# One layer of a graph network with experts on one core: turns, statistics and GpSimd's divisions re-placed in the dense net, ramps and weight casts moved in the routing

**Profile.** The page is one execution under the profiler, slowest core; times in us unless marked ns, Lnnn a source line. Parts: engine busy times, 40 slices in busy tenths (PEclk is TensorE's granted clock), DMA queues, the critical chain, the costliest instruction groups (busy, mean ns, idle before and its releaser), DMA issues. The chain is left out here.

```text
span 1186.9 us, 29888 instructions
## 1 busy us (share of the span) xinstructions
PE 939.2 (79%) x8268; PEld 797.2 (67%) x8269; DVE 814.8 (69%) x1797; ACT 667.8 (56%) x1853; POOL 655.7 (55%) x629
## 2 busy tenths in 40 slices
PE   5718888888776876777768999923599999999993
PEld 3506677777555655555558999922498999899882
DVE  5538777676777866777869887688689555555551
ACT  4536677676576665555655666662477445544541
POOL 2057777777677776775773000020667767765631
PEclk9859999999899898988988999965699999999997
DMA  5445555555555565654500000048575323322324
GB/s 162 134 127 156 160 151 158 150 159 157 150 150 146 166 185 141 191 149 127 147 6 2 2 2 2 2 144 288 170 223 152 51 49 53 49 43 43 46 33 122
DMA packets 77014, 134.90 MB, mean 114 GB/s; under 512 B 15266, under 2 KB 47212, under 8 KB 76704
## 3 DMA queue, kind: packets, MB, share of 16 engines
q0 software_dynamic: 31360, 67.73, 24.3%
q1 hardware_dynamic: 42832, 62.91, 16.5%
q10 hardware_dynamic: 2688, 2.63, 0.7%
HBM read 114.94 MB, written 21.49 MB: 115 GB/s over the span
## 5 line engine op out<-in xcount | busy, mean ns | idle before, releaser
L749 POOL DMA_INDIRECT rows<-table,src_i x384 | 376.4, 980 | 142.8 <-issue 108.6
L1119 PE MATMUL ps_sum<-wx,sel 128*128 128x264 f32 x976 | 268.5, 422 | 84.9 <-DVE wx L823 84.4
L1119 PEld LDWEIGHTS ps_sum<-wx,sel 128*128 128x128 f32 x976 | 190.1, 205 | 131.7 <-DVE wx L823 101.3
L997 ACT ACTIVATE sel<-iota_n,dst_e 128x128 f32 x488 | 155.8, 392 | 191.7 <-PE ps_sum L1119 171.3
L823 DVE TENSOR_TENSOR wx<-rows,ps_am 128x1024 f32<-128x1024 f32 x122 | 148.4, 1216 | 42.4 <-ACT ps_am L1006 39.7
L1311 ACT ACTIVATE e_hf<-e_ps_h,e_b 128x256 f32<-128x256 f32 (+1 forms) x256 | 93.5, 448 | 133.0 <-PE e_ps_h L1257 132.7
L1257 PE MATMUL e_ps_h<-e_xh,w 128*128 128x256 bf16 (+1 forms) x1024 | 153.1, 263 | 3.3 <-DVE e_xl L1338 3.0
L1271 PE MATMUL e_ps_y<-w,e_hh 128*128 x896 | 148.6, 273 | 0.5 <-issue 0.2
L1961 POOL DMA_INDIRECT sums<-e_y,dest_i x56 | 95.0, 1696 | 80.9 <-DVE e_y L2030 68.9
L1271 PE MATMUL e_ps_y<-w,e_hl 128*128 x448 | 122.1, 273 | 0.0
L1343 DVE TENSOR_TENSOR e_hl<-e_hf,e_hh 128x1024 bf16<-128x1024 f32 (+1 forms) x64 | 69.8, 1091 | 70.2 <-ACT e_hh L1316 70.2
(11 more groups left out here) (408 smaller groups left out, 1905.9 us busy)
## 6 DMA issues: line engine op xcount, KB each, us to landing
dst_all<-dst_f SPq DMA_DIRECT2D x98, 256.0 KB
acc<-in_L_ffn_W_dram SPq DMA_DIRECT2D x14, 1024.0 KB, 5.5
rows<-table,src_i POOLq DMA_INDIRECT x392
tokens<-w SPq DMA_DIRECT2D x5, 640.0 KB, 3.2
sums<-acc SPq DMA_DIRECT2D x1, 3200.0 KB, 13.6
table<-agg SPq DMA_DIRECT2D x4, 660.0 KB, 4.2
acc<-in_x_dram SPq DMA_DIRECT2D x4, 640.0 KB, 8.5
keys<-in_L_gnn_ffn_w_dram ACTq DMA_DIRECT2D x2, 1024.0 KB, 7.0
```

The costliest lines, as they stand in the source:

```text
L749: nc.gpsimd.indirect_dma_start(rows[:, slot, j, :], None, k.table, bass.IndirectOffsetOnAxis(ap=k.src_i[:, j, g:g + 1], axis=0)).then_inc( ...
L997: m = nc.scalar.activation(sel[:, i % RING, j, :], k.iota_n[:, bass.ds(b * P, P)], ACT.Abs, scale=-1.0, bias=k.dst_e[:, j, bass.ds(g, 1)])
L1119: m = nc.tensor.matmul(ps_sum[i % 2][:], sel[:, s, j, :], wx[:, s, j, :], start=(j == 0), stop=(j == JG - 1))
```

**Timings so far.**

| | us |
|---|---|
| three runs | 1180.32, 1186.78, 1187.03 |
| median | 1186.78 |
| the profiled execution, its own time | 1188.69 |
| its span | 1186.9 |
| TensorE matmul busy | 939.2 (79%) |
| VectorE busy | 814.8 (69%) |
| ScalarE busy | 667.8 (56%) |
| GpSimd busy | 655.7 (55%) |
| dense net, first to last instruction | 605.2 to 778.6 |
| routing | 778.8 to 833.2 |
| experts | 833.4 to the end |

**Task.**

```python
# x: 3125 x 256; src, dst: 50000 edges, sorted by dst
xn = _layernorm(x, axis=-1)
x = x + _L0_gnn_ref(xn, edge_index, ...) + _L0_mix_ref(xn[None], ...)[0]
x = x + _L0_ffn_ref(_layernorm(x, axis=-1)[None], ...)[0]

# _L0_gnn_ref: attention over the edges (8 heads), then a dense net on every node
out = agg.reshape(N, HEADS * HEAD_DIM) + xn @ W_res + bias
out = layer_norm(out, ln2_g, ln2_b)
ff = gelu_tanh(out @ ffn_w1 + ffn_b1) @ ffn_w2 + ffn_b2        # 256 -> 1024 -> 256
return out + ff

# _L0_ffn_ref: 8 experts, the best 2 of each token
logits = xt @ Wr + br
top_p, top_idx = jax.lax.top_k(_softmax(logits), TOP_K)
weights = top_p / top_p.sum(axis=-1, keepdims=True)
xe = xn[None, :, :] * ln_g[:, None, :] + ln_b[:, None, :]
h = gelu(einsum('end,edh->enh', xe, W1) + b1)                   # 256 -> 1024
y = einsum('enh,ehd->end', h, W2) + b2                          # 1024 -> 256
out = (weights[:, :, None] * sel).sum(axis=1)                   # sel: y of the 2 chosen experts
```

**Modification.** Seven things change. In the dense net `turn(i + 1)` stands between the two halves of `up(i)` instead of ahead of them; the statistics (`spreads`) stand behind `split_h` instead of ahead of `split_x`, in the same steps; and GpSimd waits before each division until the turns have come far enough, two tiles a turn. In the routing ScalarE writes the two ramps `to_low` and `to_high` by broadcast copies where GpSimd wrote them with iota; the order of the weights (`order_weights`) stands behind the five sets of flags instead of ahead of the third; and the casts of weight units 2 to 4 move from the routing's ScalarE program to the first step of the experts'. In the graph stage the last group, which is partly filled, gathers only the three of its four blocks of 128 rows that have edges.

```diff
--- before.py
+++ after.py
@@ -43,6 +43,7 @@
 GROUPS = -(-E // EG)
 GFULL = E // EG
 GREST = E - GFULL * EG
+REST_READS = -(-GREST // P)
 ITEMS = GROUPS + TILES - 1
 RING = 3
 GRING = 4
@@ -733,7 +734,7 @@
             turn(0, 0, first=True)
             by_pairs(eng, 1, turns, turn)
             turn(turns, turns % 2, GROUPS % GRING)
-            landed((GROUPS - 1) % GRING, (GROUPS - 1) // GRING)
+            landed((GROUPS - 1) % GRING, (GROUPS - 1) // GRING, JG - REST_READS)
 
         @block.gpsimd
         def _(pool):
@@ -745,7 +746,7 @@
                 if g >= GRING:
                     pool.wait_ge(s_wx, (word >> (NEED_BITS * slot)) & ((1 << NEED_BITS) - 1))
                     pool.sem_inc(k.s_passed, 1)
-                for j in range(JG):
+                for j in range(JG if g < GFULL else REST_READS):
                     nc.gpsimd.indirect_dma_start(rows[:, slot, j, :], None, k.table, bass.IndirectOffsetOnAxis(
                         ap=k.src_i[:, j, g:g + 1], axis=0)).then_inc(s_row[slot], 16)
             pool.wait_ge(s_add, LAST_OF_FIRST)
@@ -758,11 +759,11 @@
             def spread(g, slot):
                 sp.dma_start(dst_all[:, slot, :], k.dst_f[bass.ds(g, 1), :].to_broadcast([P, EG])).then_inc(s_dst[slot], 16)
 
-            def landed(slot, turn):
+            def landed(slot, turn, missing=0):
 
                 sp.wait_ge(s_dst[slot], (turn + 1) * 16)
                 sp.sem_inc(s_dst_in, 1)
-                sp.wait_ge(s_row[slot], (turn + 1) * (16 * JG))
+                sp.wait_ge(s_row[slot], (turn + 1) * (16 * JG) - 16 * missing)
                 sp.sem_inc(s_rows_in, 1)
             groups(sp, s_turn_sp, spread, landed)
 
@@ -1201,7 +1202,7 @@
             sums(ITEMS - 1)
 
 
-def feed_forward(nc, sb, ps, sem, n, width, name, gelu, weights, b1, xin, landed, gain, words=None, head=3, ready=None, narrow_from=None, slots=None):
+def feed_forward(nc, sb, ps, sem, n, width, name, gelu, weights, b1, xin, landed, gain, words=None, head=3, ready=None, narrow_from=None, slots=None, turn_between=False):
 
 
 
@@ -1274,8 +1275,11 @@
 
     def pe_program(pe):
         def step(i, par, own, last):
-            turn(pe, i + 1, 1 - par)
-            up(pe, i, par, own)
+            if turn_between:
+                up(pe, i, par, own, lambda: turn(pe, i + 1, 1 - par))
+            else:
+                turn(pe, i + 1, 1 - par)
+                up(pe, i, par, own)
             down(pe, i - 1, 1 - par, last)
 
         def steps(i, par, count):
@@ -1442,7 +1446,7 @@
             if second and i >= 2:
                 turn_rows(pe, i - 2)
         f = feed_forward(nc, sb, ps, sem, TILES, 1, "g", ACT.Gelu_apprx_tanh, lambda eng, _: (w, w, w), lambda eng, _: b1, xin,
-                         landed, None, None, TILES - 2, ready)
+                         landed, None, None, TILES - 2, ready, turn_between=True)
         f.ident = k.ident[:]
         batches = ((MINE, TAIL), (TAIL, 16), (16, TILES))
         spreads_at = (3, 7, 13)
@@ -1451,6 +1455,7 @@
         def _(pool):
             pool.wait_ge(k.s_rden, 3)
             for i in range(TAIL, TILES):
+                pool.wait_ge(f.s_turned, 2 + (i - TAIL) // 2)
                 divided(nc, k, pool, i)
 
         @block.tensor
@@ -1542,8 +1547,9 @@
                 if i == 2:
                     dve.wait_ge(s_w2h, 1)
                     nc.vector.tensor_tensor(w.w2l[:], k.raw2, w.w2h[:], ALU.subtract).then_inc(s_w2l, 1)
+            def aside(i, half):
                 for c in range(len(batches)):
-                    if i == spreads_at[c]:
+                    if half == 1 and i + 2 == spreads_at[c]:
                         dve.wait_ge(k.s_rows, batches[c][1] - MINE)
                         spreads(c)
 
@@ -1562,7 +1568,7 @@
 
                 dve.wait_ge(f.s_y, i + 1)
                 nc.vector.bn_stats(k.acc_stats[:, i, :], k.acc[:, i, :])
-            f.dve(dve, before, leave)
+            f.dve(dve, before, leave, aside)
             finished(TILES - 1)
             dve.wait_ge(s_logit, TILES)
             nc.vector.tensor_copy(k.logit[:], ps_l[:])
@@ -1628,8 +1634,8 @@
         ps_inv = ps("r_ps_inv", [P, 2, SUBS])
         ps_c = ps("r_ps_c", [P, COLS])
 
-        s_small, s_iota, s_link, s_var, s_root, s_xn, s_shift, s_exp_in, s_exp, s_both, s_rank = (
-            sem(n) for n in ("r_small", "r_iota", "r_link", "r_var", "r_root", "r_xn", "r_shift",
+        s_ramp, s_iota, s_link, s_var, s_root, s_xn, s_shift, s_exp_in, s_exp, s_both, s_rank = (
+            sem(n) for n in ("r_ramp", "r_iota", "r_link", "r_var", "r_root", "r_xn", "r_shift",
                              "r_exp_in", "r_exp", "r_both", "r_rank"))
         s_flags, s_inv = sem("r_flags"), sem("r_inv")
         s_share = sem("r_share")
@@ -1641,7 +1647,7 @@
         @block.sync
         def _(sp):
             fetch(k, a, sp, 0)
-            sp.dma_start(br[:], row_on_all(a.e_br)).then_inc(s_small, 16)
+            sp.dma_start(br[:], row_on_all(a.e_br)).then_inc(s_const, 16)
 
             sp.dma_start(rows_c[0:EXP * HB, :], a.e_b1.rearrange("e (b p) -> (e b) p", p=P)).then_inc(s_const, 16)
             for n, v in enumerate((a.e_lng, a.e_lnb)):
@@ -1672,10 +1678,6 @@
             nc.gpsimd.iota(spare[:].rearrange("p (s two) -> p s two", two=4), pattern=[[0, SUBS // 4], [P, 4]],
                            base=SLOT_ROWS + P, channel_multiplier=1,
                            allow_small_or_imprecise_dtypes=True).then_inc(s_iota, 1)
-            nc.gpsimd.iota(to_low[:], pattern=[[1, P], [0, LIST]], base=0, channel_multiplier=0,
-                           allow_small_or_imprecise_dtypes=True).then_inc(s_iota, 1)
-            nc.gpsimd.iota(to_high[:], pattern=[[1, SUBS], [0, LIST]], base=0, channel_multiplier=0,
-                           allow_small_or_imprecise_dtypes=True).then_inc(s_iota, 1)
             nc.gpsimd.iota(number[:], pattern=[[1, TOPK * TILES]], base=1, channel_multiplier=0,
                            allow_small_or_imprecise_dtypes=True).then_inc(s_iota, 1)
             nc.gpsimd.memset(zero[:], 0.0).then_inc(s_iota, 1)
@@ -1690,6 +1692,9 @@
 
         @block.scalar
         def _(act):
+            act.wait_ge(s_iota, 1)
+            nc.scalar.copy(to_low[:], tile_no[:].unsqueeze(2).to_broadcast([P, P, LIST])).then_inc(s_ramp, 1)
+            nc.scalar.copy(to_high[:], tile_no[:, 0:SUBS].unsqueeze(2).to_broadcast([P, SUBS, LIST])).then_inc(s_ramp, 1)
             act.wait_ge(s_var, 1)
             nc.scalar.activation(root[:], root[:], ACT.Sqrt).then_inc(s_root, 1)
 
@@ -1702,12 +1707,10 @@
                                      bias=shift[:, i:i + 1]).then_inc(s_xn, 1)
             act.wait_ge(s_exp_in, 1)
             nc.scalar.activation(best[:, 2, :], best[:, 2, :], ACT.Exp).then_inc(s_exp, 1)
-            for u in range(AHEAD, AHEAD + SPARE_RAW):
-                high(nc, k, act, u)
 
         @block.tensor
         def _(pe):
-            pe.wait_ge(s_const, 16 * 3)
+            pe.wait_ge(s_const, 16 * 4)
             nc.tensor.transpose(ps_c[:], rows_c[:], k.ident[0:COLS, 0:COLS]).then_inc(s_cols, 1)
 
             pe.wait_ge(s_both, 1)
@@ -1745,7 +1748,7 @@
 
             nc.vector.scalar_tensor_tensor(out=shift[:], in0=mean[:], scalar=-1.0, in1=rstd[:, 1], op0=ALU.mult,
                                            op1=ALU.mult).then_inc(s_shift, 1)
-            dve.wait_ge(s_iota, 9)
+            dve.wait_ge(s_iota, 7)
             nc.vector.tensor_scalar(real[:], k.pidx[:, 0:1], float(REST), None, ALU.is_lt)
             nc.vector.tensor_scalar(unreal[:], k.pidx[:, 0:1], float(REST), OUT_OF_REACH, ALU.is_ge, ALU.mult)
             link(nc.vector.tensor_scalar(lower[:], tile_no[:], k.pidx[:, 0:1], None, ALU.is_gt))
@@ -1755,7 +1758,7 @@
 
             def over_t(v):
                 return v.unsqueeze(1).to_broadcast([P, TILES, EXP])
-            dve.wait_ge(s_small, 16)
+            dve.wait_ge(s_const, 16 * 4)
 
             link(nc.vector.tensor_tensor(logit[:], logit[:], over_e(rstd[:, 0]), ALU.mult))
             link(nc.vector.tensor_tensor(logit[:], logit[:], over_t(br[:]), ALU.add))
@@ -1832,9 +1835,9 @@
 
             low_n, high_n = (v[:].rearrange("p c t -> p (c t)") for v in (low_f, high_f))
             for c in range(TILES * TOPK // LIST):
-                if c == 2:
-                    order_weights()
                 after(dve, s_inv, c - 1)
+                if c == 0:
+                    dve.wait_ge(s_ramp, 2)
                 some = slice(c * LIST, (c + 1) * LIST)
                 at = flags[:, c % 2]
                 where, by_n, by_p = at[:, 0:P], at[:, P:P + SUBS], at[:, P + SUBS:]
@@ -1844,6 +1847,7 @@
                 link(nc.vector.tensor_tensor(by_n, by_p, number[:, some].unsqueeze(1).to_broadcast([P, SUBS, LIST]), ALU.mult))
                 nc.vector.tensor_scalar(by_p, by_p, k.pidx[:, 0:1], None, ALU.mult).then_inc(s_flags, 1)
 
+            order_weights()
             dve.wait_ge(s_inv, TILES * TOPK // LIST)
```

(7 more changed lines are left out.)

**Estimate beforehand.** Dense net, routing and experts in a row set the end, so only shorter waits ahead of matmuls or an earlier experts' start count: 1186.8 - 5 - 2.5 - 0.5 = 1178.8 us, range 1171 to 1186.

**Effect.** New time over old: 0.9953, so close to no change.

The changed kernel takes 1177.26 us (median of 12 runs, 1174.06 to 1180.53), the kernel before 1183.86 us (median of 12 runs, 1178.32 to 1187.03). The ratio is 0.9953 with a 95% interval of 0.9934 to 0.9971: 3 to 8 us faster, under 1%. The profiled executions are 12 us apart (1186.9 and 1174.9 us of span), so about half of what stands between these two traces is not the change; the table by stage shows where.

The account below looks back on a forecast made before the run.

Parts of the forecast that it names:

- the routing: Routing stage: its moves win 8.7 us there, of which 5 us are credited at the rows' arrival at 853.1.
- The ramps: Routing's start: ScalarE makes them in about 1.7 us; root near 782.2 instead of 785.9, 3.7 us won, not 5.
- The weight order: Routing's lists: put behind the flags, it fills VectorE's 2.35 us wait for TensorE and wins 1.7 us.
- The casts: Routing's end: without the last cast, ended at 833.15, the stage closes with VectorE near 824.5.
- queue behind weights and bias: Experts' start: the shares' transfer, 3.52 us, queues behind landing weights and broadcast bias; 5 of 8.7 us credited.
- The dense net: Dense net: tile 2's 5.98 us wait nearly goes, later waits grow, VectorE's first steps quicken; net 2.5 us won.
- three smaller ones: Dense net: tile 3 waits about 3.4 us; two later statistics delay the next split by some 2.5 us each.
- a drop behind the later waits: Dense net: TensorE's clock drops to 1.2 GHz, each costing 2.5 us; about 1189 us; slower by over 1%: 0.05.
- The cause of the long wait: Dense net, tile 2: TensorE waited 5.98 us for the split, with four statistics and their chain ahead of it.
- The gather: Graph stage: dropping the last group's gather wins 0.5 us.

**Why the prediction was right, and where its steps were not.**

The forecast was a small gain, 8 us, ending at 1178.8 us in a range of 1171 to 1186; measured were 1177.26 us and a ratio of 0.9953 (0.9934 to 0.9971), that is 5.6 us by the ratio. It set out from 1186.8 us, the median of three runs; over twelve runs the kernel before takes 1183.86. So the nearness of 1178.8 to 1177.26 is partly luck: the start was 2.9 us too high and the gain 1.4 to 2.4 us too large, and the two errors partly cancel.

- **The main cause is the routing, and it was sized right.** The routing picks the experts, builds the lists of rows and casts the first weights. The forecast gave its three moves (ramps from GpSimd to ScalarE, the order of the experts' weights worked out behind the flags instead of among them, three casts out to the experts' block) 5 us. With these alone the kernel took 1177.93 us against 1182.9, ratio 0.9947 (0.9922 to 0.9973), as much as the whole change, and the stage fell from 54.5 to 48.3 us.
- **The ramps: right.** While GpSimd wrote the ramps, a VectorE operation of 25 elements took 3.53 us, and it takes 0.18 us with the ramps on ScalarE. The forecast that ScalarE's two copies and its table load would leave 3.7 of the 5 us held: the root starts 3.6 us earlier in the stage. Of the 3.6 us 0.4 were lost behind the root, at a wait for the constants' transfer that the forecast didn't have. In the trace of before, two VectorE operations with two inputs ran at 0.19 and 0.20 us beside the same ramp, and the two with one input that followed were held, for 3.53 us beside this ramp and 1.81 us beside the next. This agrees with the Trainium skill, page "SBUF — State Buffer", section "Who interferes with whom": one-input operations such as `tensor_scalar` can enter a mode that takes the ports shared with GpSimd, and the one that comes second is blocked for the other's whole instruction, while two-input operations contend only with GpSimd instructions that read.
- **The weight order: right, 1.6 us where 1.7 were forecast.** It was to fill VectorE's wait for TensorE's last list. That wait fell from 2.35 to 0.33 us, and from the first flags to the copy of the lists VectorE took 13.2 us instead of 14.8. TensorE's own 50 matmuls, which now run for 11.08 us without a gap, bound the rest.
- **The casts: right that they ended the stage, wrong in what would eat the gain.** The forecast said that the stage would close with VectorE and that the transfer of the shares (how much each token takes of its two experts) would then queue behind weights and bias, so that 5 of 8.7 us would remain. The transfer took 3.64 us where it took 3.52, and nothing queued. The missing 2.5 us lie ahead of it: VectorE's chain ended 4.8 us sooner in the stage, not 5.3, and the next block opened 2.2 us after VectorE's last operation instead of 0.3 us after the last engine. The profile names TensorE's sequencer as the releaser. In those 2.2 us only the DMA engines worked, with weights and rows, at 0.98 of their time a microsecond before the opening and at 0.12 when it came. So the traffic that the forecast feared may have held the opening in place of the shares' transfer, but no run shows that it did. The 5 us, 5.7 as measured at the rows' arrival, came out by a step that was wrong. With the casts alone moved the stage took 52.3 us, with the ramps and the order alone 51.5, with all 48.3: each half alone wins 2.2 and 3.0 us, together 6.2.
- **The dense net: not shown.** The forecast was 2.5 us, and the pair of traces of before and after seems to show it (173.7 and 171.1 us). But with the dense net's moves alone the kernel had a ratio of 0.9987 (0.9967 to 1.0008) and a stage of 174.6 us, and kernels with an untouched dense net took 172.2 to 173.7 us. The dense net's moves were the turn between the halves, GpSimd's divisions paced, and the statistics behind the splits. The last was to trade the 5.98 us wait ahead of tile 2 for three smaller ones. Two of these came true, 3.06 us ahead of tile 3 (3.4 forecast) and 3.10 behind the second batch of statistics (2.5 forecast), but only 0.7 behind the third (2.5 forecast). The size missed is that of the clock: after a wait of 3.06 us one execution was granted 0.70 of TensorE's 2.4 GHz over 5 us, with some 3 us of them at the lower level of 1.2 GHz, and another 1.00. The forecast had named a drop behind the later waits as the way to a slower kernel, but its sum had nothing for it. Of the two traces with all of the dense net's moves one took 3.5 us longer than the other in this stage, with 0.4 us less of waits for VectorE, and with a mean granted clock of 0.95 against 0.98.
- **The cause of the long wait was placed wrongly in part.** The forecast put the 5.98 us down to statistics that stand ahead of the split. With the statistics left there, and only GpSimd paced and the turn moved, the wait was 1.47 us, and the statistics' stretch took 2.4 us instead of 4.2: most of the wait went with GpSimd's work beside VectorE and with the turn's place, which were not run apart.
- **The gather: nothing.** 0.5 us were forecast; alone it gave a ratio of 1.0001 (0.9979 to 1.0023). The graph stage's 4.7 us between the two traces are within the spread: with an untouched graph stage the dense net started between 600.3 and 607.3 us.

Left open: whether the dense net's moves gain 0 or 2 us, and what holds a block's opening for 2 us after every engine's last instruction. Ahead of the experts transfers were under way in that time, but ahead of the dense net, where the opening came 2.5 us late in three of eight traces, there were none. Open too is why the gathered rows of the experts landed in 3.3 us in two of eight traces and in 7.5 to 8.4 in the others, which is worth 4 to 5 us by itself.

**What to carry to other kernels.**

In a chain of small operations, look first for one that takes twenty times its neighbours' time, and for what another engine runs beside it. Here that was GpSimd's ramp, and moving it won 3.6 of some 5 us, since its new owner, ScalarE, had the next step of the chain behind it. When two engines end a stage close together, shortening only one shows less than that one wins: VectorE's chain ended 4.7 us sooner in the kernel with the ramps and the order alone, and the stage was 3.0 us shorter. So size such a change by the engine that will end the stage after it. A stage's length in one pair of traces is no proof of a gain of 2 us; look at the same stage in kernels that don't touch it.

**What the runs showed of the hardware.**

- The opening of a block after the last engine's last instruction takes 0.3 us in most places, but 2.5 us at the graph stage's end in three of eight executions, 2.2 us behind the routing in both kernels with all of its moves, and 1.3 us in the kernel with the casts alone moved.
- The second load of gathered rows at the experts' start landed 7.5 to 8.4 us after its issue in six traces and 3.3 or 3.4 us in two, those of the kernels that changed the dense net alone and whose code there is that of before; the stretch to the rows' arrival took 15.5 or 15.6 us in those two and 19.7 to 20.6 in the six.
- ScalarE wrote 1,280 broadcast columns in 1.26 us where GpSimd's iota took 4.18.
